# Index list first, the third q/k chunk asked for after the gathers, x and the convolution in column halves

## The edit

The index list is the first load of SyncE's queue. GpSimd does one gather of 16 rows into a spare tile before the real ones, which nobody waits for. SyncE asks for q/k chunk 2, then `spos`, then chunk 3 as soon as GpSimd has issued the four gathers. The four row tiles of x are scaled one by one as they land; x is transposed into two banks, rounded in two halves of 256 columns, and the convolution is multiplied in these two halves, ahead of the q/k products of chunk 2. The split of the convolution weights moves from VectorE to ScalarE (`_hi`) and GpSimd (`_lo`), and the rounding of `spos` to ScalarE. The exponentials of both softmaxes are written to PSUM banks. The declarations of semaphores are left out here, and so is a wait for the mask ahead of the first scores.

```diff
 HALF = 2 * P
+REHEARSED = 16
...
         tr = [ctx.enter_context(nc.psum_tensor(f"tr{i}", [P, T], F32)) for i in range(2)]
+        x_bank = (tok[0], tok[1])
+        conv_bank = tr[1]
+        exp_bank = (tr[0], tok[0])
         vo_bank = (tr[0], tr[1], acc[2], acc[3])
...
             def pair(dst, src, c, loaded):
...
+            sp.dma_start(idx[:, :], x_idx).then_inc(idx_loaded, 16)
             sp.dma_start(raw_qk[:, 0, 0, :], wqk[0:P, 0, :]).then_inc(q0_loaded, 16)
-            sp.dma_start(idx[:, :], x_idx).then_inc(idx_loaded, 16)
             pair(raw_qk, wqk, 1, qk_loaded)
...
             sp.dma_start(conv_bias[:, :], conv_b.rearrange("(p a) -> p a", a=1)).then_inc(conv_loaded, 16)
-            sp.dma_start(spos_f[:, :, :], spos).then_inc(conv_loaded, 16)
+            sp.wait_ge(gathers_asked, 1)
             pair(raw_qk, wqk, 2, qk_loaded)
-            sp.wait_ge(gathered[NT - 1], 16)
+            sp.dma_start(spos_f[:, :, :], spos).then_inc(spos_loaded, 16)
             pair(raw_qk, wqk, 3, qk_loaded)
...
                 pool.memset(x_lo[:, 0:PAD].bitcast(F32), 0.0).then_inc(consts, 1)
-                pool.wait_ge(consts, 7)
+                pool.wait_ge(consts, 8)
                 pool.affine_select(out=ident[:, :], in_=ident[:, :], compare_op=ALU.not_equal, fill=1.0,
...
+
+            def rehearse_gather():
+
+                pool.indirect_dma_start(
+                    spare[0:REHEARSED, :], None, emb,
+                    bass.IndirectOffsetOnAxis(ap=first_row[0:REHEARSED, :].bitcast(U32), axis=0)).then_inc(rehearsed, 16)
...
+            def tell_gathers_asked():
+
+                pool.sem_inc(gathers_asked, 1)
+
+            def conv_lo_part():
+
+                pool.wait_ge(xs_ready, NT)
+                pool.wait_ge(conv_hi_ready, 1)
+                pool.tensor_tensor(conv_lo[:, :, :], conv_f[:, :, :], conv_hi[:, :, :].bitcast(F32), ALU.subtract)\
+                    .then_inc(conv_lo_ready, 1)
+
...
             def tok_h():
-                pool.wait_ge(x_lo_ready, 1)
+                pool.wait_ge(x_lo_ready, 2)
                 pool.tensor_tensor(h[:, 0, :], x_hi[:, PAD:].bitcast(F32), x_lo[:, PAD:].bitcast(F32), ALU.add)\
...
             constants()
+            rehearse_gather()
             gather()
+            tell_gathers_asked()
+            conv_lo_part()
             wqk2_lo_part(1)
...
+            def conv_hi_part():
+
+                act.wait_ge(conv_loaded, 2 * 16)
+                copy(conv_hi[:, :, :], conv_f[:, :, :]).then_inc(conv_hi_ready, 1)
+
+            def spos_hi_part():
+
+                act.wait_ge(spos_loaded, 16)
+                copy(spos_hi[:, :, :], spos_f[:, :, :]).then_inc(spos_hi_ready, 1)
+
             def tok_exp_rows(n, src):
...
                 for j in range(NT):
-                    ins = act.activation(ex[n][:, j, :], src[:, j, :], ACT.Exp, bias=nmx[:, n, j:j + 1],
+                    ins = act.activation(exp_bank[n][:, cols(j)], src[:, j, :], ACT.Exp, bias=nmx[:, n, j:j + 1],
                                          accum_out=esum[:, n, j:j + 1])
...
-            def tok_x():
-
-                act.wait_ge(x_ps, 1)
-                copy(x_hi[:, PAD:], tok[0][:, :]).then_inc(x_hi_ready, 1)
+            def tok_x(half):
+
+                at = slice(half * HALF, (half + 1) * HALF)
+                act.wait_ge(x_ps, half + 1)
+                copy(x_hi[:, PAD + at.start:PAD + at.stop], x_bank[half][:, at]).then_inc(x_hi_ready, 1)
...
             def tok_conv():
                 act.wait_ge(conv_ps, 1)
-                act.activation(h[:, 2, :], tok[0][:, :], ACT.Identity, bias=conv_bias[:, 0:1])\
+                act.activation(h[:, 2, :], conv_bank[:, :], ACT.Identity, bias=conv_bias[:, 0:1])\
                    .then_inc(h_ready[2], 1)
...
             weight_hi(raw_qk, wqk_hi, 1, qk_loaded, wqk_hi_ready)
+            conv_hi_part()
+            tok_x(0)
+            tok_x(1)
             weight_hi(raw_qk, wqk_hi, 2, qk_loaded, wqk_hi_ready)
-            tok_x()
             tok_exp_rows(0, xs)
+            spos_hi_part()
             weight_hi(raw_qk, wqk_hi, 3, qk_loaded, wqk_hi_ready)
-            act.wait_ge(conv_loaded, 3 * 16)
             tok_conv()
...
             def tok_x():
-                pe.wait_ge(xs_ready, 1)
                 for j in range(NT):
-                    ins = pe.transpose(tok[0][:, cols(j)], xs[:, j, :], ident[:, :])
-                ins.then_inc(x_ps, 1)
+                    pe.wait_ge(xs_ready, j + 1)
+                    ins = pe.transpose(x_bank[j // 2][:, cols(j)], xs[:, j, :], ident[:, :])
+                    if j % 2:
+                        ins.then_inc(x_ps, 1)
...
             def tok_conv():
-                pe.wait_ge(small_split, 6)
-                pe.wait_ge(x_lo_ready, 1)
-                split_product(tok[0][:, :], [((conv_hi[:, k, :], conv_lo[:, k, :]),
-                                              (x_hi[:, k:k + T], x_lo[:, k:k + T])) for k in range(TAPS)])\
-                    .then_inc(conv_ps, 1)
+                for half in range(2):
+                    if half == 0:
+                        pe.wait_ge(conv_lo_ready, 1)
+                    pe.wait_ge(x_lo_ready, half + 1)
+                    at = half * HALF
+                    ins = split_product(conv_bank[:, at:at + HALF],
+                                        [((conv_hi[:, k, :], conv_lo[:, k, :]),
+                                          (x_hi[:, at + k:at + k + HALF], x_lo[:, at + k:at + k + HALF]))
+                                         for k in range(TAPS)])
+                ins.then_inc(conv_ps, 1)
             def tok_ext(n):
...
                 if n:
-                    pe.wait_ge(tok_exp, 2)
+                    pe.wait_ge(tok_norm, 2)
+                else:
+                    pe.wait_ge(spos_lo_ready, 1)
                 split_product(tok[1 - n][:, :], [((spos_hi[:, n, :], spos_lo[:, n, :]),
...
             qk_terms(1, (0, 1, 2))
-            pe.wait_ge(consts, 9)
+            pe.wait_ge(consts, 10)
             tok_x()
+            tok_conv()
             qk_terms(2, (0, 1))
-            tok_conv()
             tok_sel(0)
...
             def constant_parts():
-                dve.wait_ge(consts, 9)
+                dve.wait_ge(consts, 10)
                 dve.tensor_copy(ident_bf[:, :], ident[:, :]).then_inc(small_split, 1)
...
-            def small_parts():
-                dve.wait_ge(conv_loaded, 3 * 16)
-                dve.tensor_copy(conv_hi[:, :, :], conv_f[:, :, :]).then_inc(small_split, 1)
-                dve.tensor_copy(spos_hi[:, :, :], spos_f[:, :, :]).then_inc(small_split, 1)
-                dve.wait_ge(small_split, 4)
-                sub(conv_lo[:, :, :], conv_f[:, :, :], conv_hi[:, :, :]).then_inc(small_split, 1)
-                sub(spos_lo[:, :, :], spos_f[:, :, :], spos_hi[:, :, :]).then_inc(small_split, 1)
+            def spos_lo_part():
+                dve.wait_ge(spos_hi_ready, 1)
+                sub(spos_lo[:, :, :], spos_f[:, :, :], spos_hi[:, :, :]).then_inc(spos_lo_ready, 1)
...
                     dve.wait_ge(gathered[j], 16)
-                dve.scalar_tensor_tensor(out=flat(xs), in0=flat(xs), scalar=EMB_SCALE, in1=flat(pos_sb),
-                                         op0=ALU.mult, op1=ALU.add).then_inc(xs_ready, 1)
-                dve.wait_ge(xs_ready, 1)
+                    dve.scalar_tensor_tensor(out=xs[:, j, :], in0=xs[:, j, :], scalar=EMB_SCALE, in1=pos_sb[:, j, :],
+                                             op0=ALU.mult, op1=ALU.add).then_inc(xs_ready, 1)
+
+            def tok_xs_max():
+
+                dve.wait_ge(xs_ready, NT)
                 dve.tensor_reduce(nmx[:, 0, :], xs[:, :, :], AX_X, ALU.max, negate=True).then_inc(tok_max, 1)
...
                 dve.wait_ge(tok_rec, n + 1)
-                dve.tensor_tensor(ex[n][:, :, :], ex[n][:, :, :], spread(ersum[:, n, :]), ALU.mult)\
+                dve.tensor_tensor(ex[n][:, :, :], exp_bank[n][:, :].rearrange("p (j e) -> p j e", j=NT),
+                                  spread(ersum[:, n, :]), ALU.mult)\
                    .then_inc(tok_norm, 1)
-            def tok_x_lo():
-                dve.wait_ge(x_hi_ready, 1)
-                sub(x_lo[:, PAD:], tok[0][:, :], x_hi[:, PAD:]).then_inc(x_lo_ready, 1)
+            def tok_x_lo(half):
+                at = slice(half * HALF, (half + 1) * HALF)
+                dve.wait_ge(x_hi_ready, half + 1)
+                sub(x_lo[:, PAD + at.start:PAD + at.stop], x_bank[half][:, at],
+                    x_hi[:, PAD + at.start:PAD + at.stop]).then_inc(x_lo_ready, 1)
...
             wqk_lo_part(1)
-            small_parts()
             tok_xs()
-            tok_x_lo()
+            tok_x_lo(0)
+            tok_x_lo(1)
+            tok_xs_max()
             tok_softmax(0)
+            spos_lo_part()
             wqk_lo_part(3)
```

(12 more changed lines are left out.)

## What the kernel has to compute

```python
def reference(ids, emb, conv_w, conv_b, spos0, spos1, qkv, o_proj, gamma, beta, weight, bias):  # ids: 8 x 512
    x = emb[ids] * sqrt(128) + positional_encoding(512, 128)      # 512 tokens x 128
    x = x.transpose(0, 2, 1)                                      # channels x tokens
    xc = causal_conv(x, conv_w, taps=3) + conv_b                  # 128 channels
    y0 = concat([x,  einsum('bjt,jk->bkt', softmax(x,  axis=1), spos0)], axis=1)
    y1 = concat([xc, einsum('bjt,jk->bkt', softmax(xc, axis=1), spos1)], axis=1)
    h = concat([y0, y1], axis=1)                                  # 512 rows x 512
    # h is then taken as 512 rows of 512
    h = h + attention(layernorm(h), qkv, o_proj, gamma, beta)     # causal, residual inside
    h = h + ffn_int8(layernorm(h), weight, bias)
    return h
```

## Where the time went without the edit

| what | value |
|---|---|
| time, median of 3 (lowest to highest) | 95.05 us (93.49 to 95.61) |
| the profiled execution: time, span of its slowest core | 93.53 us, 91.7 us |
| spans of the 8 cores | 88.5 to 91.7 us |
| granted TensorE clock, mean over the span, by core | 0.974 to 0.998 |
| busy share of the span: TensorE, VectorE, GpSimd, ScalarE | 88%, 68%, 55%, 48% |
| one 512 KB load of `wqk`, from issue to landing (median of 3) | 6.0 us |
| one 512 KB load of `wvo`, from issue to landing (median of 4) | 8.0 us |
| chain that ended last, share of the span | TensorE 45%, GpSimd 15%, VectorE 13%, issue 10%, DMA 7%, ScalarE 5% |

### Its profile

The page is one execution under the profiler, slowest core; times in us unless marked ns, Lnnn a source line. Parts: engine busy times, 40 slices in busy tenths (PEclk is TensorE's granted clock), DMA queues, the critical chain, the costliest instruction groups (busy, mean ns, idle before and its releaser), DMA issues.

```text
span 91.7 us, 1314 instructions; the slowest of 8 cores (88.5 to 91.7 us)
## 1 busy us (share of the span) xinstructions
PE 80.3 (88%) x451; PEld 65.7 (72%) x452; DVE 62.3 (68%) x115; ACT 43.7 (48%) x94; POOL 50.2 (55%) x75
## 2 busy tenths in 40 slices
PE   5959932999999989999999997999999999998810
PEld 5927712788888758887799976979999877764500
DVE  0162459384559958988999449978468728789860
ACT  4024040854897938657264022224239558568400
POOL 5018739430799987887910340029980900767860
PEclk9999999589999999999999999999999999999998
DMA  0979626979899000000000000000000000030035
GB/s 19 249 202 308 206 75 195 304 247 298 227 297 155 3 0 0 4 0 7 7 0 0 0 0 0 0 0 0 7 0 0 0 0 0 0 114 0 0 135 208
DMA packets 4214, 7.49 MB, mean 82 GB/s; under 512 B 944, under 2 KB 1968, under 8 KB 4208
## 3 DMA queue, kind: packets, MB, share of 16 engines
q1 hardware_dynamic: 3792, 6.76, 26.5%
q0 software_dynamic: 128, 0.26, 1.2%
q10 hardware_dynamic: 288, 0.39, 1.2%
HBM read 6.36 MB, written 1.05 MB: 81 GB/s over the span
## 4 chain that ended last, share of the span: by engine, by line
PE 45%; POOL 15%; DVE 13%; issue 10%; DMA 7%; ACT 5%; DVEq 0%; SPq 0%; POOLq 0%; ACTq 0%
POOL wvo_lo L338 9%; PE acc L651 6%; PE acc L741 6%; PE tr L790 5%; DMA idx<-in_x_idx 5%; DVE ex L1149 4%; PE acc L712 3%; PE acc L764 3%; PE acc L864 3%; DMA xs<-in_emb,idx 3%; PE tok L790 3%; PE acc L817 3%; POOL xs L318 3%; PE acc L809 3%; PE acc L810 3%
## 5 line engine op out<-in xcount | busy, mean ns | idle before, releaser
L338 POOL TENSOR_TENSOR wvo_lo<-raw_vo,wvo_hi 128x512 fp32r<-128x512 f32 x6 | 8.9, 1527 | 4.4 <-ACT wvo_hi L451 4.4
L451 ACT ACTIVATE wqk_hi<-acc 128x512 fp32r<-128x512 f32 x8 | 4.8, 599 | 13.2 <-PE acc L764 6.7
L651 PE MATMUL acc<-zt_hi,qk_hi 128*128 128x256 f32 x32 | 9.2, 286 | 0.0
L651 PE MATMUL acc<-zt_lo,qk_hi 128*128 128x256 f32 x32 | 9.0, 281 | 0.0
L651 PE MATMUL acc<-zt_hi,qk_lo 128*128 128x256 f32 x32 | 9.0, 281 | 0.0
L451 ACT ACTIVATE wqk_hi<-raw_qk 128x1024 fp32r<-128x1024 f32 (+1 forms) x4 | 3.8, 948 | 8.3 <-DMA raw_qk<-in_wqk 8.3
L318 POOL DMA_INDIRECT xs<-in_emb,idx x4 | 4.7, 1176 | 5.1 <-DMA idx<-in_x_idx 4.2
L506 ACT ACTIVATE zt<-tok,bet,gam 128x128 f32<-128x128 f32 x16 | 6.0, 461 | 2.5 <-PE tok L753 2.5
L378 POOL TENSOR_SCALAR raw_qk<-raw_qk 128x512 f32<-128x512 f32 x4 | 2.9, 725 | 7.4 <-issue 7.4
L931 DVE TENSOR_TENSOR wqk_lo<-acc,wqk_hi 128x512 fp32r<-128x512 f32 x8 | 5.3, 671 | 1.8 <-ACT wqk_hi L451 1.8
L764 PE MATMUL acc<-vo_hi,zt_hi 128*128 128x512 f32 x16 | 6.4, 400 | 0.0
(11 more groups left out here) (187 smaller groups left out, 250.2 us busy)
## 6 DMA issues: line engine op xcount, KB each, us to landing
raw_vo<-in_wvo SPq DMA_DIRECT2D x4, 512.0 KB, 8.0
raw_qk<-in_wqk SPq DMA_DIRECT2D x3, 512.0 KB, 6.0
raw_qk<-in_ffn_w SPq DMA_DIRECT2D x1, 1024.0 KB, 8.3
out<-raw_vo SPq DMA_DIRECT2D x3, 256.0 KB, 2.1
raw_qk<-in_wqk SPq DMA_DIRECT2D x1, 256.0 KB, 4.4
raw_qk<-in_wqk ACTq DMA_DIRECT2D x1, 256.0 KB, 4.6
pos_sb<-in_pos SPq DMA_DIRECT2D x1, 256.0 KB, 8.1
fb_bc<-in_ffn_b SPq DMA_DIRECT2D x1, 256.0 KB, 9.2
```

What stands on the lines that cost most here:

```text
L338: pool.tensor_tensor(wvo_lo[:, c, a, :], raw_vo[:, c, a, :], wvo_hi[:, c, a, :].bitcast(F32), ALU.subtract).then_inc(wvo_lo_ready, 1)
L451: return act.activation(dst, src, ACT.Copy, **kw)
L651: ins = pe.matmul(out_ap, l, r, start=(n == 0), stop=(n == len(terms) - 1))
```

## Measured

The kernel now needs 3.7% more time.

The changed kernel is slower: 97.53 us, median of 5 runs (97.46 to 97.71), against 95.05 us, in this comparison also a median of 5 (93.49 to 95.61); the ratio is 1.037, 95% interval 1.025 to 1.049. The profiled execution took 97.46 us with a span of 95.7 us, against 93.53 and 91.7 us. Before and after each give the slowest core, which is core 4 before and core 2 after; the 8 spans after are 91.2 to 95.7 us, the mean granted clocks 0.934 to 0.999.

A forecast was written before the change was run, and what follows sets the result against it. TensorE was taken to be held by the token rows, then the chain by GpSimd's `wvo_lo`; gap 3.3 and clock 1.4, less 0.4 (later q chunk), 0.4 (half-width matmuls) and 0.8 (waits), gave 3.1 us: 92.0 us, range 90.0 to 94.6.

The forecast's parts named there:

- Chunk 2 is asked for at about 9.8 us: SyncE's q/k load: requested at about 9.8 instead of 4.25 us, rounded at 15, just before the convolution is done at 16.
- The last gather at 11.3 us: GpSimd's row gathers: index list first and a spare gather bring the last landing from 13.56 to about 11.3 us.
- forecast 3: Index list load: estimated to land in about 3 us when asked for first, against 4.33 us behind a q chunk.
- The 3.34 us gap closes: TensorE after chunk 1: x ready at about 11.7 instead of 15.39 us ends its idling, giving 3.3 us.
- small waits: TensorE: waits between the halves and for chunk 2 take 0.8 us off the gain.
- The clock, a gain of 1.4 us: TensorE behind the gap: full clock instead of 0.53 for 3.35 us gives about 1.4 us.
- 18 half-width products cost 0.4 us more: Convolution on TensorE: 18 half-width matmuls cost some 0.4 us more than 9 full ones.
- The way to the other side: Chunk 2 takes 8 us, is rounded at 19 us; TensorE idles 3 us, loses its clock; time 96 us.
- The size of the gain: Whole kernel: 3.3 + 1.4 - 0.4 - 0.4 - 0.8 = 3.1 us; faster by over 2% given 0.74.
- The estimate of some 4 us for a chunk 2 asked for late: q/k chunk 2 load: asked for at about 9.8 us, it needs some 4 us to land.

## Afterwards

### Why the prediction was wrong

The main cause of the measured slowdown is that SyncE's large loads were asked for before the last gathers were issued, and that the last of these then took 8.4 us instead of 2.4 us to land. With that early request alone put into the old kernel it was 4.9% slower (1.038 to 1.061); with that one part mended in the changed kernel, by a memset in place of the bare increment of the semaphore, the ratio to the old kernel went from 1.037 to 0.987. Chunk 2 alone ahead of the gathers cost nothing that shows in the time: with the mended release and chunk 2 asked for ahead of it the ratio was 0.984 (0.976 to 0.993). So the loss came with chunk 3 and the v/o chunks.

- **"Chunk 2 is asked for at about 9.8 us": wrong, and the step that failed.** It was asked for at 6.97 us on the slowest core. The prediction read the order of the code as the order of time on GpSimd: increment behind gathers, so after them. The trace shows SyncE's request, which that increment releases, 2.54 us ahead of the start of the fourth gather. Chunk 3 and the v/o chunks followed with no wait at all, where the old kernel had held them until the last gather had landed.
- **The last gather at 11.3 us: wrong, mostly for the same reason.** The issue was roughly right: the index list landed in 3.87 us (forecast 3, before 4.33), and the last gather was issued 1.6 us earlier. The landing was taken over from a trace in which chunk 3 and the v/o chunks were not yet asked for. Now the engines ran at 320 GB/s from 12.2 to 19.4 us, and the last gather landed at 17.93 us. Even with all these loads held until it had landed, it landed at 11.0 to 13.1 us, on 7 of 8 cores later than forecast. By the Trainium skill, DMA: Bandwidth & Descriptors, section "Issuing engines are not separate DMA queues", the DMAs of all issuing engines run on the same 16 DMA engines and interleave there. The trace agrees: the last gather took 8.4 us instead of 2.4 us to land, and its last data packet began 7.7 us after the issue instead of 1.9 us. By the same page, section "Queues, rings and completion order", a completion is counted only after every earlier write of that DMA engine, across its queues; for the last gather that wait was short, 0.6 us from the end of the last data packet to the landing, against 0.4 us before.
- **"The 3.34 us gap closes": wrong.** TensorE was idle 5.27 us up to the convolution, where before it was idle 3.32 us up to chunk 2's products. Of the 5.27 us 4.7 us were for x and 0.6 us for `conv_lo`, which the change puts behind all of x on GpSimd. The prediction had 0.8 us for small waits, between the halves and for chunk 2, and did not name this one; it stayed, at 0.75 us on 6 of 8 cores, when the release was mended.
- **The clock, a gain of 1.4 us: wrong in sign.** That idle time ahead of a low clock costs twice was read rightly; since the gap grew, so did the stretch behind it, with a clock of 0.59 for 6.92 us, where it had been 0.53 for 3.35 us (which is 1.6 us and not 1.4 us by that row's own numbers). The transposes of the convolution's result, the first work that both kernels reach with the same products behind them, started 4.5 us later.
- **18 half-width products cost 0.4 us more: somewhat too much, and of no weight.** At full clock they took 2.43 us, the nine before 2.27 us.
- **The way to the other side was named, with the wrong mechanism.** It had TensorE idle 3 us for a late chunk 2, at 96 us, and gave a loss of over 2% a chance of 0.05. The idle time came, but for x. That chunk 2 can be too late was seen only where the loads were held until the last gather had landed: TensorE waited up to 2.4 us for a rounded q/k chunk, and the ratio was 1.002 (0.990 to 1.015).
- **The size of the gain, with the release mended: 3.1 us was too much.** With the memset the ratio of 0.987 is a gain of about 1.2 us. The clock term came in: the granted clock was 1.00 from chunk 1 to the transposes of the convolution's result on all 8 cores, where it had been low on 3 of 8. The gap did not close: TensorE was idle there 1.1 us in the median of the cores, where it had been idle 1.9 us. x was ready 2.1 us earlier in the median, not 3.7 us, and the transposes started 0.6 us earlier in the median and 1.2 us on the slowest core. ScalarE waited for a v/o chunk on 6 of 8 cores, at most 2.4 us, before on 2 of 8, and it read the convolution's result 1.3 to 3.2 us after the convolution had ended, where it had been 0.1 us, as it rounds chunks 2 and 3 ahead of it. Which of these keeps the rest is open: no run moved one of them alone. The estimate of some 4 us for a chunk 2 asked for late was about right: with the memset it took 3.4 to 5.3 us to land, by core.

The rival explanation, that the new order of the work is slower in itself, fell: with all of it kept and the loads asked for as before, the ratio was 0.994 (0.991 to 0.997).

### What to carry to other kernels

A semaphore that is to say "these DMAs have been issued" must here be counted up by work of the engine that issues them, not by a bare increment: a bare one released the loads 2.2 to 3.3 us before the last of four gathers had started. Before a wait ahead of large loads is loosened, look at which small transfers it protected, and price them with the new traffic beside them. And measure a lead where both kernels have the same work behind them: with the release mended the convolution ended 2.8 us earlier in the median of the cores, but eight products had only moved behind it, and at the next work that both kernels reach with the same products behind them 0.6 us was left.

### What the runs showed of the hardware that was not expected

- A bare semaphore increment on GpSimd passed two of four indirect DMAs that stood before it (SyncE's request came 0.07 to 0.27 us after the start of the second, 8 cores), and three of four in the old kernel, without the spare gather (1.51 to 1.52 us after the start of the first, 8 cores). A memset in its place ran at 9.83 us, when the fourth, started at 8.88 us, was issued.
- The last of four gathers of 128 rows, 64 KB each, took 2.4 to 3.5 us to land in the old kernel (all figures over 8 cores) and 2.6 to 3.4 us with chunk 2, chunk 3 and v/o held until it had landed. With these loads asked for before it was issued it took 6.9 to 8.4 us in the changed kernel and 7.0 to 8.5 us in the old one.
- An earlier issue did not by itself bring an earlier landing. In the changed kernel with the loads asked for as before, the last gather was issued 2.1 us earlier in the median than in the old kernel and landed at 13.0 to 14.8 us, against 13.1 to 14.1 us; it took 3.2 to 6.1 us, and the second gather 8.97 us on the slowest core.
- The first gather of a kernel took 1.80 to 1.82 us on GpSimd in the old kernel, and the second 0.94 to 0.95 us. Behind a spare one of 16 rows, which took 1.19 us, the first real one took 0.98 to 1.18 us in the changed kernel, but the second then took 1.2 to 1.9 us on 5 of 8 cores. From the start of the first to that of the fourth it was 4.3 us instead of 4.7 us in the median, so that the spare gather saved less than its first figure says.
